# Splitting five of nine experts' weights during the end of attention

## What was changed

Experts 0 to 4 are split within attention: the schedule gets an item "w" behind steps 145, 147, 149, 151 and 153, and GpSimd calls `split(e)` there. Experts 5 to 8 are split one ahead of each `power` of the feed-forward layer, and none comes after the last. The loads no longer wait for the end of attention; the load of expert e waits until expert e - 2 is split, since there are two load buffers in place of three. The two arrays of split weights become one, `wall`, whose first five experts lie in memory that attention's tensors leave free (`kept`).

```diff
--- before.py
+++ after.py
@@ -46,12 +46,15 @@
 I = 352
 IC = [(0, 128), (128, 128), (256, 96)]
 NI = len(IC)
+EXPERT = 4 * I + 2 * NI * D
 EPS = 1e-5
 SCALE = HD ** -0.5
 NEG = -1e30
 HALF = 2 * R
 NPS = 4
-NW = 3
+NW = 2
+PRE = 5
+FIRST_SPLIT = 145
 NTL = S * TOPK // P + E - 1
 KT = TOPK * T
 NXG = 8
@@ -182,6 +185,8 @@
             put(where["R", (g - 1, c)] + 1, "q", g, c)
             put(value_end[g - 1, c], "v", g, c)
             assert where["Q", (g, c)] > where["R", (g - 1, c)] + 1
+    for e in range(PRE):
+        put(FIRST_SPLIT + 2 * e, "w", e)
     for n in range(4 * NS):
         put(SPARE + n, "x", n // NS, n % NS)
     closing = defaultdict(list)
@@ -317,11 +322,15 @@
         rope_sb = sb("rope_sb", [P, T, 3, HD // 2])
 
 
+        wgu = [sb(f"wgu{n}", [P, 2, I]) for n in range(NW)]
+        wdn = [sb(f"wdn{n}", [P, NI, D]) for n in range(NW)]
+
         att = ExitStack()
 
         def sba(name, shape, dt=F32):
             return att.enter_context(nc.sbuf_tensor(name, shape, dt))
 
+        sba("kept", [P, PRE, EXPERT])
         rot_all = sba("rot_all", [P, T, 2, H, HD])
         v_all = sba("v_all", [P, T, H, HD])
         qg = sba("qg", [P, T, G, HALF], BF16)
@@ -343,6 +352,16 @@
         rot_a = probs[0][:, :, 2 * D:4 * D]
         rot_b = probs[1][:, :, 0:2 * D]
         att.close()
+
+        wall = sb("wall", [P, E, EXPERT], F32R)
+
+        def wall_gu(e, part):
+
+            return wall[:, e, part * 2 * I:(part + 1) * 2 * I].rearrange("p (k i) -> p k i", k=2)
+
+        def wall_dn(e, part, rows, chunks):
+
+            return wall[0:rows, e, 4 * I:EXPERT].rearrange("p (c k d) -> p c k d", c=NI, k=2)[:, chunks, part, :]
 
         def turned_parts(bank):
 
@@ -390,10 +409,6 @@
         gap = sb("gap", [P, T])
         egap = sb("egap", [P, T])
         wtop = sb("wtop", [P, TOPK, T])
-        wgu = [sb(f"wgu{n}", [P, 2, I]) for n in range(NW)]
-        wdn = [sb(f"wdn{n}", [P, NI, D]) for n in range(NW)]
-        wall_gu = sb("wall_gu", [P, E, 2, 2, I], F32R)
-        wall_dn = sb("wall_dn", [P, E, NI, 2, D], F32R)
         result = attn
 
         mlp_mem = ExitStack()
@@ -480,7 +495,6 @@
             sp.dma_start(b2_bc[:], b2.rearrange("(o n) -> o n", o=1).to_broadcast([P, D])).then_inc(ld_c, 16)
 
 
-            sp.wait_ge(attn_done, NG * NS + 1)
             for e in range(E):
                 n = e % NW
                 if e >= NW:
@@ -540,6 +554,19 @@
                 pool.wait_ge(var_ready, s + first + 1)
                 pool.tensor_tensor(rstd[:, t4], var[:, t4], mhalf[:, 0:SUP], ALU.pow).then_inc(pow_done, 1)
 
+            def split(e):
+
+                n, rows = e % NW, IC[2][1]
+                pool.wait_ge(ld_gu[n], 32 * (e // NW + 1))
+                pool.tensor_copy(wall_gu(e, 0), wgu[n][:])
+                pool.wait_ge(ld_dn[n], 32 * (e // NW + 1))
+                pool.tensor_copy(wall_dn(e, 0, P, slice(0, 2)), wdn[n][:, 0:2, :])
+                pool.tensor_copy(wall_dn(e, 0, rows, 2), wdn[n][0:rows, 2, :]).then_inc(e_hi, 1)
+                pool.wait_ge(e_hi, e + 1)
+                pool.tensor_tensor(wall_gu(e, 1), wgu[n][:], wall_gu(e, 0).bitcast(F32), ALU.subtract)
+                pool.tensor_tensor(wall_dn(e, 1, P, slice(0, 2)), wdn[n][:, 0:2, :], wall_dn(e, 0, P, slice(0, 2)).bitcast(F32), ALU.subtract)
+                pool.tensor_tensor(wall_dn(e, 1, rows, 2), wdn[n][0:rows, 2, :], wall_dn(e, 0, rows, 2).bitcast(F32), ALU.subtract).then_inc(e_lo, 1)
+
             fills = [0]
 
             def filled(kind, g, c):
@@ -609,6 +636,8 @@
                         filled(kind, *args)
                     if kind == "x":
                         residual(*args)
+                    if kind == "w":
+                        split(*args)
                     if kind == "M":
                         j, t4 = BLOCKS.index(args), slice(args[1] * SUP, (args[1] + 1) * SUP)
                         pool.wait_ge(max_ready, j + 1)
@@ -660,27 +689,10 @@
                                pattern=[[1, P]], channel_multiplier=-1).then_inc(tables, 1)
             pool.wait_ge(attn_done, NG * NS + 1)
 
-            def split(e):
-
-                n, rows = e % NW, IC[2][1]
-                pool.wait_ge(ld_gu[n], 32 * (e // NW + 1))
-                pool.tensor_copy(wall_gu[:, e, 0, :, :], wgu[n][:])
-                pool.wait_ge(ld_dn[n], 32 * (e // NW + 1))
-                pool.tensor_copy(wall_dn[:, e, 0:2, 0, :], wdn[n][:, 0:2, :])
-                pool.tensor_copy(wall_dn[0:rows, e, 2, 0, :], wdn[n][0:rows, 2, :]).then_inc(e_hi, 1)
-                pool.wait_ge(e_hi, e + 1)
-                pool.tensor_tensor(wall_gu[:, e, 1, :, :], wgu[n][:], wall_gu[:, e, 0, :, :].bitcast(F32), ALU.subtract)
-                pool.tensor_tensor(wall_dn[:, e, 0:2, 1, :], wdn[n][:, 0:2, :], wall_dn[:, e, 0:2, 0, :].bitcast(F32), ALU.subtract)
-                pool.tensor_tensor(wall_dn[0:rows, e, 2, 1, :], wdn[n][0:rows, 2, :], wall_dn[0:rows, e, 2, 0, :].bitcast(F32), ALU.subtract).then_inc(e_lo, 1)
-
             power(NS - 1, 1)
-            split(0)
-            split(1)
             for s in range(NS):
+                split(PRE + s)
                 power(s, 1 + NS)
-                split(s + 2)
-            for e in range(NS + 2, E):
-                split(e)
 
             def gather(j):
                 if j >= NXG:
@@ -1303,7 +1315,7 @@
                             pe.wait_ge(silu_done if k == 0 else h_ready, j - 1)
                         for m, (x, part) in enumerate(((xh, 0), (xl, 0), (xh, 1))):
                             last = pe.matmul(bank[j % 2], x[j % 2][:],
-                                             wall_gu[:, bass.ds(expert[j], 1), part, k, :].rearrange("p o i -> p (o i)"),
+                                             wall[:, bass.ds(expert[j], 1), (part * 2 + k) * I:(part * 2 + k + 1) * I].rearrange("p o i -> p (o i)"),
                                              start=(m == 0), stop=(m == 2))
                         last.then_inc(full, 1)
                 if 2 <= it < NTL + 2:
@@ -1320,7 +1332,7 @@
                         pe.wait_ge(y_ready, j)
                     pe.wait_ge(hl_ready, j + 1)
                     for c, (a, rows) in enumerate(IC):
-                        both = wall_dn[0:rows, bass.ds(expert[j], 1), c, :, :].rearrange("p o k d -> p (o k d)")
+                        both = wall[0:rows, bass.ds(expert[j], 1), 4 * I + c * 2 * D:4 * I + (c + 1) * 2 * D].rearrange("p o d -> p (o d)")
                         pe.matmul(y_bank, h_hi[j % 2][0:rows, c, :], both, start=(c == 0), stop=False)
                         last = pe.matmul(y_bank[:, 0:D], h_lo[j % 2][0:rows, c, :], both[:, 0:D], start=False, stop=(c == NI - 1))
                     last.then_inc(y_full, 1)
```

## What the kernel has to compute

```python
x = x + attn_block(layernorm(x))      # causal attention, 16 heads of 8; then a GELU feed-forward of 512 with its own residual
h = layernorm(x).reshape(2048, 128)
probs = softmax(h @ Wr)               # 9 experts
w, idx = top_k(probs, 2);  w = w / sum(w)
cw = zeros(2048, 9).at[arange(2048)[:, None], idx].add(w)
hidden = silu(h @ Wg[e]) * (h @ Wu[e])   # for every expert e, 352 wide
x = x + sum_e cw[:, e] * (hidden @ Wd[e])
```

## The kernel as it stood

| what | value |
|---|---|
| median of 3 runs | 715.8 us (714.26 to 717.99) |
| the profiled execution itself | 717.98 us |
| its span in the trace | 716.2 us |
| busy: PE, DVE, ACT, POOL | 581.2, 522.3, 439.5, 300.1 us |
| last diagonal mask before step 144 on POOL | 465.12 to 465.75 us |
| GpSimd's nine splits | 517.97 to 573.37 us |
| last `power` on POOL | 555.37 to 556.38 us |
| `source`, the last list the gathers need, on DVE | begins at 590.43 us |
| first gather on POOL | begins at 591.59 us |

### Profiler output for the unedited kernel

How to read it: one execution, slowest core, us unless ns; L and a number is a source line. 1 busy time by engine, 2 the same in 40 slices (tenths; PEclk the granted TensorE clock), 3 DMA queues, 4 the chain that set the end, 5 groups by cost and what they waited for, 6 DMA issues and landing times.

```text
span 716.2 us, 13856 instructions
## 1 busy us (share of the span) xinstructions
PE 581.2 (81%) x4518; PEld 285.7 (40%) x4518; DVE 522.3 (73%) x1144; ACT 439.5 (61%) x914; POOL 300.1 (42%) x561
## 2 busy tenths in 40 slices
PE   0655988898999999999999989998799136999880
PEld 0431323233333244232343232332367126998770
DVE  2675878988979979979989889631267883676654
ACT  1431356769879889888988888888333104554442
POOL 6498123034256733242130211110376906777760
PEclk9975579999999999999999999999799557999995
DMA  5000000000000000000000000000332301111226
GB/s 127 0 1 1 1 0 1 1 2 2 1 1 2 1 2 2 1 2 1 1 1 2 1 1 1 1 1 1 92 90 61 90 1 41 46 49 48 49 40 176
DMA packets 23940, 16.93 MB, mean 24 GB/s; under 512 B 5711, under 2 KB 22578, under 8 KB 23872
## 3 DMA queue, kind: packets, MB, share of 16 engines
q1 hardware_dynamic: 16992, 9.49, 4.8%
q0 software_dynamic: 2560, 4.73, 2.6%
q10 hardware_dynamic: 4320, 1.84, 1.1%
HBM read 11.85 MB, written 4.72 MB: 23 GB/s over the span
## 4 chain that ended last, share of the span: by engine, by line
PE 57%; DVE 14%; ACT 10%; POOL 8%; issue 7%; DMA 3%; SPq 0%; DVEq 0%; POOLq 0%; ACTq 0%
PE ps L1133 17%; PE ps L1202 13%; ACT probs L776 8%; DVE mpart L922 6%; PE ps L1305 5%; PE ps L1173 4%; PE ps L1186 3%; PE ps L1189 2%; PE ps L1324 2%; PE ps L1235 2%; PE ps L1228 2%; DMA xg<-xn_rows,source 2%; PE ps L1169 1%; PE ps L1315 1%; POOL y_rows L694 1%
## 5 line engine op out<-in xcount | busy, mean ns | idle before, releaser
L922 DVE TENSOR_REDUCE mpart<-ps 128x1 f32<-128x512 f32 (+3 forms) x640 | 344.0, 604 | 59.9 <-PE ps L1191 31.8
L776 ACT ACTIVATE probs<-ps 128x512 f32<-128x512 f32 (+3 forms) x640 | 295.8, 548 | 67.3 <-PE ps L1202 66.2
L1202 PE MATMUL ps<-qmT,kz 64*128 64x512 bf16 (+3 forms) x640 | 181.1, 357 | 19.1 <-ACT probs L776 10.5
L1133 PE MATMUL ps<-probs,vg 128*32 128x512 f32 (+3 forms) x1280 | 152.7, 550 | 2.8 <-POOL probs L628 1.5
L1186 PE MATMUL ps<-kz,qT 64*128 64x512 bf16 x384 | 134.0, 401 | 4.6 <-DVE mpart L922 3.3
L1202 PEld LDWEIGHTS ps<-qmT,kz 64*128 64x128 bf16 x640 | 43.9, 94 | 181.4 <-ACT probs L776 143.1
L628 POOL TENSOR_SCALAR_AFFINE_SELECT probs<-probs 128x512 f32<-128x512 f32 x64 | 40.6, 634 | 171.1 <-ACT probs L776 171.1
L1189 PE MATMUL ps<-kz,qT 64*128 64x384 bf16 (+3 forms) x256 | 67.7, 323 | 3.2 <-DVE mpart L922 1.5
L1305 PE MATMUL ps<-wall_gu,xh 128*128 x160 | 50.8, 361 | 4.3 <-issue 4.1
L688 POOL DMA_INDIRECT xg<-xn_rows,source x40 | 40.9, 1023 | 30.2 <-DVE source L1049 18.2
L1190 PE MATMUL ps<-maskb,identb 64*128 64x128 bf16 x256 | 52.9, 229 | 0.0
(11 more groups left out here) (186 smaller groups left out, 879.3 us busy)
## 6 DMA issues: line engine op xcount, KB each, us to landing
wgu<-in_L_ffn_Wg SPq DMA_DIRECT2D x9, 176.0 KB, 2.3
wgu<-in_L_ffn_Wu SPq DMA_DIRECT2D x9, 176.0 KB, 2.5
wdn<-in_L_ffn_Wd SPq DMA_DIRECT2D x9, 128.0 KB, 2.4
x_in<-in_L_attn_x SPq DMA_DIRECT2D x4, 256.0 KB, 4.8
xn_rows<-xn SPq DMA_DIRECT2D x4, 256.0 KB, 3.3
x_in<-y_rows SPq DMA_DIRECT2D x4, 256.0 KB, 5.5
yk<-y_rows ACTq DMA_DIRECT2D x4, 256.0 KB, 6.1
out<-attn SPq DMA_DIRECT2D x4, 256.0 KB, 2.5
```

Of the source, the lines that this page charges most:

```text
L776: act.activation(probs[k % NPS][:, h, off:W], sT[(n["S"] - 1) % NB][:, 0:W - off], ACT.Exp, scale=SCALE).then_inc(exp_done, 1)
L922: v.tensor_reduce(out=mpart[j % 2][:, i, h, c:c + 1], in_=spot((kind, args))[:, 0:reading], axis=AX, op=ALU.max).then_inc(mx_free, 1)
L1133: last = pe.matmul(po[h * R:(h + 1) * R, off:W], vg[:, b, h, :], probs[k % NPS][:, h, off:W], start=(b == 0), stop=(b == SUP * (s + 1) - 1))
L1202: pe.matmul(sT[(n["S"] - 1) % NB][:, 0:W - off], kz[rows_of(h), g % 2, h // 2, b * P:(b + 1) * P], queries("R", (g, s))[rows_of(h), h // 2 ...
```

## Timing with the edit

Faster: a run takes 1.1% less time than it did.

| | before | after |
|---|---|---|
| median | 715.7 us of 4 runs (714.26 to 717.99) | 708.29 us of 4 runs (706.46 to 709.89) |
| ratio, 95% interval | | 0.9886 (0.9851 to 0.992) |
| the profiled execution | 717.98 us, span 716.2 | 706.97 us, span 705.1 |
| from `xn` of the last tokens to `gap` | 556.42 to 573.71, 17.29 us | 553.73 to 561.96, 8.23 us |

The kernel is faster by 7.4 us by the medians; the ratio makes it 8.2 us, with 5.7 to 10.7 as its interval.

A forecast was written before the change was run, and what follows sets the result against it. ScalarE's exponentials and TensorE were taken to bound late attention, VectorE alone the routing. Gains of 2.1 and 6.9 us, less 0.3 for attention and 0.3 for loads, gave 8.4 us: 707.4 us, range 704.0 to 710.8.

The forecast's parts named there:

- The main cause: Routing: VectorE alone is the chain, four splits run beside it until 573.37 us, and the gain lies there.
- the search: Routing, search for the two best experts: 14.3 us, of which 28 undisturbed operations need 7.4, so 6.9 us go.
- The two terms of the sum: Routing: 2.1 us from normalising the last tokens and 6.9 us from finding the two best experts.
- The normalisation: Routing, last tokens: 3.09 us against 1.02 with no split beside it, so 2.1 us come back.
- Attention: Last sixteen steps: five splits, 22.5 us, fit GpSimd's idle time before the mask; slower VectorE operations off the chain cost 0.3 us.
- The feed-forward layer: Splits behind the first three power operations stay, only for other experts, so nothing changes.
- The start: Two experts' loads, 1.06 MB, start about 8.4 us into the kernel; bandwidth shared with constants costs 0.3 us.
- The opposite case: Attention slowed by a quarter over 23 us (5.8 us), first projections held up 6 us: 719 us; chance of slower 0.02.

## Afterwards

### Why the prediction was right, and which sizes were off

**The main cause.** VectorE alone carries the chain in the routing, and before the change GpSimd ran four splits beside it. They held VectorE up by 9.1 us: from the normalisation of the last tokens to the end of the search for the two best experts it took 17.29 us before and 8.23 after. With the work of four splits put back there on GpSimd, without any load and with nothing else changed, this stretch took 16.80 us, the changed kernel 717.19 us and its ratio to the kernel before was 1.0001 (0.9987 to 1.0015). With the last four splits moved behind the last power operation, and five still done in attention, the stretch took 17.31 us and the kernel 716.32 us. So the gain comes from emptying that stretch of GpSimd work, and moving splits into attention counts only because it makes room for that. The prediction put the gain there and gave this reason.

**The two terms of the sum.** The normalisation was to give back 2.1 us and gave 1.97 (3.09 to 1.12); the search was to give 6.9 and gave 7.07 (14.28 to 7.21). Both were worked out from operations of one kind and size with and without a split beside them. The first is a little large because it took 3.09 from the timeline and 1.02 from the chain of waits, which leaves out the overlap with the operation before; in the timeline those same four operations of the kernel before took 1.11 us.

**The mechanism.** The prediction said only that operations are slower beside a split. The runs show the form of it: a small VectorE operation that meets a running GpSimd operation ends just behind it. With splits repeated beside the search, an operation of 4 elements took 1.29 us in place of 0.17, for it met a subtraction of 1.72 us; all 14 operations that were over 0.1 us longer than usual ended 0.02 to 0.14 us behind one of GpSimd. That is a wait and not a slower rate: with a split's work cut into pieces of 64 and 88 elements GpSimd was busy for 8.69 of 8.83 us beside the same stretch, and VectorE lost 0.62 us. Reductions (0.19 us beside a subtraction), and an operation whose tensor input is in PSUM (0.20 us beside a subtraction of 1.78 us in the kernel before), weren't held up. The Trainium skill, "SBUF — State Buffer", section "Who interferes with whom", describes this as a port pair that VectorE shares with GpSimd, locked for a whole instruction; it counts `tensor_scalar` in a two-port mode among those that need it, and operations with two SBUF inputs when the GpSimd instruction reads SBUF, and `tensor_reduce` not. The traces agree for whole splits: 1.29 and 1.39 us for the first two kinds beside a subtraction, 0.19 for a reduction. They don't bear out a wait for the whole of a short instruction: four `tensor_scalar` operations took 1.12 us, as alone, beside casts of 88 elements that follow one another without a gap.

**Not another engine's traffic.** ScalarE copying 24 times 352 elements in the same memory, beside the second half of the search, left the stretch at 8.22 us and the kernel at 708.99 us. The same section of the Trainium skill says that ScalarE never waits on anyone and has ports of its own; the trace agrees for VectorE's side of it. Beside the normalisation it wasn't tried.

**Attention and the feed-forward layer.** I took off 0.3 us for five splits beside the last sixteen steps of attention. They cost nothing visible: between the diagonal masks ahead of them and behind them it is 34.08 us with and without them. VectorE's operations there did get longer, as forecast, one of 4 elements to 1.02 us from 0.16, but VectorE is off the chain there. GpSimd needed 24.0 us, with two power operations in between, where 22.5 for the splits alone had been taken. The feed-forward layer, where I forecast no change, took 38.36 us before and 38.37 after, from the first to the last power operation.

**The start.** I took off 0.3 us for two experts' loads behind the inputs; they are issued from 8.63 us on. The first projection starts at 18.62 us in place of 18.68, so this term was zero.

**The total.** The forecast was 8.4 us: 2.1 and 6.9, less 0.3 twice. Measured, the first two terms make 9.04 us and the other two nothing. The medians give 7.4 us and the ratio 8.2, within 5.7 to 10.7. The profiled executions differ by 11.1 us, of which 2.7 lie ahead of the first power operation behind attention and go with TensorE's granted clock (0.96 against 1.00 from 100 to 140 us, where the two kernels do the same work), 9.05 between there and the end of the search, and 0.65 are given back in the expert stage. That the median, 708.29 us, lies within 0.9 us of the forecast 707.4 is in part luck: the two terms that measured nothing brought the forecast nearer by 0.6 us, and single runs lie 3 to 5 us apart.

**What would have turned it.** The opposite case was exponentials and matmuls slowed by a quarter over 23 us, and a first projection held up by 6 us. Neither came: 34.08 us of attention in both kernels, and 18.62 us for 18.68.

### What to carry to other kernels

Look for stretches where VectorE alone is the chain with many small operations, and see whether GpSimd runs long operations beside it: compare an operation with one of its kind and size that stands alone. If so, move GpSimd's work to where VectorE is off the chain, as here; what matters is which stretch is emptied, not how early the work is done. Where it can't be moved, cutting it into short operations is the other way: a split in pieces of 64 and 88 elements cost VectorE about 0.7 us in place of 2.2 whole (1.40 us for two, 8.75 for four), for 1.8 times the GpSimd time (7.83 us for 4.34). That extra time can itself end up on the chain. Four splits in pieces would take GpSimd some 31 us, an estimate from 4 times 7.83, and in the changed kernel it has 26.15 us between the last power operation and the first gather. Four in pieces were not run.

### What the runs showed of the hardware that was not expected

- The wait shrinks by more than the length of the piece. GpSimd's casts of 704 and 256 elements took 0.77 and 0.40 us, which gives, as an estimate, 0.8 ns an element and 0.2 us that is fixed; a piece of 88 would then have 0.07 us of elements in 0.26. If VectorE waits only for the part that moves elements, the loss of 0.62 us is plain, where I had expected 3 to 4 from waits as long as a piece. That was not tested by itself.
- Four normalisation operations of 128 elements each took 1.12 us beside GpSimd's casts of 88 elements, exactly as long as alone, and 3.09 us beside a whole split's three casts, of up to 704 elements, and its first subtraction.
- TensorE's granted clock differs between executions in an early stretch with equal work. From 100 to 140 us its mean was 0.96 in the kernel before, 1.00 (2.4 GHz throughout) in the changed kernel and 0.91 in both runs that repeat splits in the routing, 400 us later. In each it came behind 40 us with a mean of 0.55 to 0.58 in which TensorE was busy for 29 to 30 us. What decides it was not tried.
